# Graph layers: order of the last additions and the last tiles' tails

### Which function is being tuned?

```python
def layernorm(x): return (x - mean(x)) / sqrt(var(x) + 1e-5)        # over the 256 features

def gnn_0(h, w, W, b, src, dst):                                    # one weighted layer
    hw = h @ W
    return relu(segment_sum(hw[src] * w[:, None], dst, N) + b)

def gnn_1(x, W, b, src, dst):                                       # three hops
    out_norm = clip(out_degree, 1) ** -0.5
    in_norm = clip(in_degree, 1) ** -0.5
    h = x
    for i in range(3):
        h = h * out_norm[:, None]
        h = segment_sum(h[src], dst, N)
        h = h * in_norm[:, None]
        h = h @ W[i] + b[i]
        if i < 2:
            h = relu(h)
    return h

x = layernorm(x + gnn_0(x, edge_weight, W0, b0, src, dst))          # x: (3125, 256) f32
x = layernorm(x + gnn_1(x, W1, b1, src, dst))                       # 50000 edges, sorted by dst
```

### What was edited?

Three things are done. The additions of the last two blocks of a hop (where tile 23 has its tail inside the last unit) and that of the last block of layer 0 are made ahead of tile 23's tail. In hops 1 and 2, VectorE makes the remainders of tiles 22 and 23 and the low part of tile 21 ahead of tile 24's bias step, and ScalarE makes tile 23's middle part ahead of tile 24's high part. In the same hops VectorE, and no longer ScalarE, makes tile 24's f32 value. A wait on layer 0's tile 23 is put ahead of hop 1's first dense matmul.

```diff
--- before.py
+++ after.py
@@ -653,6 +653,14 @@
             nc.scalar.activation(norm[:, 0, :], norm[:, 0, :], ACT.Sqrt).then_inc(s_norm, 1)
             act.wait_ge(s_norm, 1)
 
+            def middle(f, m):
+                act.wait_ge(S[f]["rem"], m + 1)
+                nc.scalar.copy(hp[:, m, 1, :], vv_of(f)[:, m % 4, :]).then_inc(S[f]["mid"], 1)
+                if f == 0:
+                    nc.scalar.copy(acc[:, :, m * P:(m + 1) * P],
+                                   zcol[:, 0:1].unsqueeze(2).to_broadcast([P, HALVES, P])
+                                   ).then_inc(S[1]["clear"], 1)
+
             def tail(f, steps):
 
                 s = S[f]
@@ -664,23 +672,21 @@
                         nc.scalar.activation(sd[:, t % 4:t % 4 + 1], mv[:, t % 4, 1:2], ACT.Sqrt,
                                              bias=epsc[:, 0:1]).then_inc(s["std"], 1)
                     a = t - 1
+                    closing = 0 < f < HOPS and a == NT - 1
+                    if closing:
+                        middle(f, t - 2)
                     if not last and 0 <= a < NT:
                         act.wait_ge(s["nrm"], a + 1)
                         if a >= 4:
                             act.wait_ge(s["low"], a - 3)
                         scale = norm[:, 0, a:a + 1]
-                        nc.scalar.activation(vv[:, a % 4, :], xp[:, a % 4, :], ACT.Relu if f else ACT.Copy,
-                                             scale=scale)
+                        if not closing:
+                            nc.scalar.activation(vv[:, a % 4, :], xp[:, a % 4, :], ACT.Relu if f else ACT.Copy,
+                                                 scale=scale)
                         nc.scalar.activation(hp[:, a, 0, :], xp[:, a % 4, :], ACT.Relu if f else ACT.Copy,
                                              scale=scale).then_inc(s["vhi"], 1)
-                    m = t - 2
-                    if not last and 0 <= m < NT:
-                        act.wait_ge(s["rem"], m + 1)
-                        nc.scalar.copy(hp[:, m, 1, :], vv[:, m % 4, :]).then_inc(s["mid"], 1)
-                        if f == 0:
-                            nc.scalar.copy(acc[:, :, m * P:(m + 1) * P],
-                                           zcol[:, 0:1].unsqueeze(2).to_broadcast([P, HALVES, P])
-                                           ).then_inc(S[1]["clear"], 1)
+                    if not last and 0 <= t - 2 < NT and not closing:
+                        middle(f, t - 2)
 
             tail(0, range(NT + 2))
 
@@ -1067,6 +1073,16 @@
                 v("tt", scf[:, 2:3], scf[:, 2:3], scf[:, 0:1], ALU.mult)
                 vec.tensor_copy(scal[:, 4:5], scf[:, 2:3]).then_inc(s_path, 1)
 
+            def remainder(f, t):
+                vv, k = vv_of(f), t % 4
+                dve.wait_ge(S[f]["vhi"], t + 1)
+                vec.tensor_tensor(vv[:, k, :], vv[:, k, :], hp[:, t, 0, :], ALU.subtract).then_inc(S[f]["rem"], 1)
+
+            def low_part(f, t):
+                vv, k = vv_of(f), t % 4
+                dve.wait_ge(S[f]["mid"], t + 1)
+                vec.tensor_tensor(hp[:, t, 2, :], vv[:, k, :], hp[:, t, 1, :], ALU.subtract).then_inc(S[f]["low"], 1)
+
             def tail(f, steps):
 
                 s = S[f]
@@ -1075,6 +1091,11 @@
                 xp, vv = xp_of(f), vv_of(f)
                 for step in steps:
                     t = step
+                    closed = 0 < f < HOPS and t >= NT - 1
+                    if closed and t == NT - 1:
+                        remainder(f, t - 2)
+                        low_part(f, t - 3)
+                        remainder(f, t - 1)
                     if t < NT:
                         k = t % 4
                         dve.wait_ge(s["lin"], t + 1)
@@ -1099,6 +1120,9 @@
                         else:
                             vec.scalar_tensor_tensor(xp[:, k, :], lin_bank(f, t), norm[:, 1, t:t + 1],
                                                      b1s[:, f - 1, :], ALU.mult, ALU.add).then_inc(s["nrm"], 1)
+                            if closed:
+                                dve.wait_ge(s["nrm"], NT)
+                                v("ts", vv[:, k, :], xp[:, k, :], norm[:, 0, t:t + 1], 0.0, ALU.mult, ALU.max)
 
                     k, kb = t % 4, (t - 1) % 4
                     before = normed and 1 <= t < NT + 1
@@ -1115,18 +1139,15 @@
                     if normed and t < NT:
                         dve.wait_ge(s_dve, stats)
                         vec.bn_aggr(mv[:, k, :], bst[:, k, :]).then_inc(s["var"], 1)
-                    t = step - 2
-                    if not last and 0 <= t < NT:
-                        k = t % 4
-                        dve.wait_ge(s["vhi"], t + 1)
-                        vec.tensor_tensor(vv[:, k, :], vv[:, k, :], hp[:, t, 0, :],
-                                          ALU.subtract).then_inc(s["rem"], 1)
-                    t = step - 3
-                    if not last and 0 <= t < NT:
-                        k = t % 4
-                        dve.wait_ge(s["mid"], t + 1)
-                        vec.tensor_tensor(hp[:, t, 2, :], vv[:, k, :], hp[:, t, 1, :],
-                                          ALU.subtract).then_inc(s["low"], 1)
+                    if not last and 0 <= step - 2 < NT and not closed:
+                        remainder(f, step - 2)
+                    if not last and 0 <= step - 3 < NT and not closed:
+                        low_part(f, step - 3)
+                    if closed and step == NT:
+                        low_part(f, NT - 3)
+                        remainder(f, NT - 1)
+                        low_part(f, NT - 2)
+                        low_part(f, NT - 1)
 
             select = [
                 lambda: vec.tensor_tensor(per_block(dsel), per_block(dst), per_chunk(gbase), ALU.subtract),
@@ -1167,8 +1188,8 @@
             for b in range(UB):
                 add_gather(NU - 1, b, gst)
                 if b == HALF:
-                    tail(0, range(LATE_REST - 2, LATE_REST))
-            tail(0, range(LATE_REST, NT + 3))
+                    tail(0, [LATE_REST - 2])
+            tail(0, range(LATE_REST - 1, NT + 3))
             dve.wait_ge(s_norm, 1)
 
             dve.wait_ge(s_path, 1)
@@ -1267,7 +1288,8 @@
                 for i in range(HOP_UNITS):
 
                     def between(pair):
-                        tail_steps(tails_at(f, i, (UB - 1,) if pair else range(UB - 1)))
+                        split = UB - 2 if i == HOP_UNITS - 1 else UB - 1
+                        tail_steps(tails_at(f, i, range(split, UB) if pair else range(split)))
                         if f == 1 and pair and i in DEGREES:
                             scale(SCALED.index(DEGREES[i]))
 
@@ -1452,6 +1474,8 @@
                 def dense_tile(n):
 
                     g, t = divmod(n, NT)
+                    if n == 0 and f == 1:
+                        pe.wait_ge(prev["free"], LATE_REST)
                     if g == 0:
                         pe.wait_ge(prev["low"], t + 1)
                     if n == NT and f == 1:
```

### What does the profiler show before the change?

One profiled execution on the slowest core, in us unless ns is written; L12 is line 12 of the kernel. 1 busy time (PEld: TensorE's weight loads), 2 busy tenths in 40 slices (PEclk: granted clock), 3 DMA queues, 4 the chain that ended last, 5 costly groups with the idle time before them and its releaser, 6 DMA issues.

```text
span 1041.4 us, 19199 instructions
## 1 busy us (share of the span) xinstructions
PE 935.0 (90%) x6337; PEld 649.5 (62%) x6396; DVE 649.8 (62%) x2623; ACT 260.8 (25%) x598; POOL 750.4 (72%) x775
## 2 busy tenths in 40 slices
PE   4699999999999988888889999989999977999985
PEld 3598887777777777577634455665444654444554
DVE  8899999888888873779652213483122374122578
ACT  8433433333333320224320001262000253000001
POOL 7777777777777777777627777583777776777774
PEclk9999999999999999978889999998999999999998
DMA  5333333333333333567545555573555676555676
GB/s 152 97 98 101 100 101 101 97 103 101 100 103 102 103 103 104 154 190 221 178 154 158 160 155 150 153 229 115 159 159 157 178 238 206 164 158 158 189 233 191
DMA packets 68648, 152.86 MB, mean 147 GB/s; under 512 B 14884, under 2 KB 38670, under 8 KB 68544
## 3 DMA queue, kind: packets, MB, share of 16 engines
q0 software_dynamic: 41616, 121.49, 40.6%
q1 hardware_dynamic: 26928, 30.09, 8.6%
HBM read 130.29 MB, written 21.22 MB: 145 GB/s over the span
## 4 chain that ended last, share of the span: by engine, by line
PE 36%; POOL 25%; DVE 17%; issue 13%; DMA 8%; DVEq 1%; ACT 0%
POOL rows L537 19%; PE psA L1465 11%; PE psW L1465 8%; DMA rows<-hp_d,src 7%; POOL rows L570 6%; PE psA L1369 5%; DVE W L932 3%; PE psG L1297 2%; PE psG L1441 2%; PE psH L1441 2%; DVE A L916 2%; PE psW L1297 2%; DVE hp L960 2%; DVE hp L957 1%; PE psA L1384 1%
## 5 line engine op out<-in xcount | busy, mean ns | idle before, releaser
L537 POOL DMA_INDIRECT rows<-x_in,src x391 | 392.7, 1004 | 121.6 <-issue 116.7
L570 POOL DMA_INDIRECT rows<-hp_d,src x357 | 344.2, 964 | 147.0 <-issue 97.9
L1465 PE MATMUL psA<-A,hp 128*128 128x512 bf16 x863 | 203.0, 379 | 2.1 <-issue 0.2
L1297 PEld LDWEIGHTS psG<-W,rows 128*128 128x128 f32 x784 | 170.9, 312 | 50.8 <-DMA rows<-x_in,src 28.4
L1297 PEld LDWEIGHTS psW<-W,rows 128*128 128x128 f32 x780 | 166.5, 306 | 52.8 <-DMA rows<-x_in,src 29.1
L1297 PE MATMUL psG<-W,rows 128*128 128x32 f32 (+1 forms) x784 | 170.9, 382 | 13.9 <-DMA rows<-x_in,src 5.8
L1297 PE MATMUL psW<-W,rows 128*128 128x32 f32 (+1 forms) x780 | 165.5, 374 | 18.2 <-issue 9.3
L614 ACT CAST hp<-psA 128x400 bf16<-128x400 f32 x280 | 124.1, 496 | 227.8 <-PE psA L1323 131.5
L1465 PEld LDWEIGHTS psA<-A,hp 128*128 128x128 bf16 x900 | 82.3, 98 | 86.5 <-issue 0.4
L1369 PE MATMUL psA<-W,acc 128*128 128x256 f32 x396 | 119.8, 434 | 13.4 <-DVE acc L1210 5.4
L1210 DVE TENSOR_TENSOR acc<-acc,psG 128x128 f32 x90 | 26.0, 289 | 160.6 <-PE psG L1441 141.9
(11 more groups left out here) (163 smaller groups left out, 863.5 us busy)
## 6 DMA issues: line engine op xcount, KB each, us to landing
hp_d<-hp SPq DMA_DIRECT2D x75, 192.0 KB, 2.9
rows<-x_in,src POOLq DMA_INDIRECT x391
rows<-hp_d,src POOLq DMA_INDIRECT x357
x_d<-ring SPq DMA_DIRECT2D x25, 128.0 KB, 2.1
ring<-x_d SPq DMA_DIRECT2D x25, 128.0 KB, 3.6
ring<-x_in SPq DMA_DIRECT2D x24, 128.0 KB, 3.5
out<-ring SPq DMA_DIRECT2D x24, 128.0 KB
W<-w_in SPq DMA_DIRECT2D x1, 768.0 KB, 4.8
```

Source lines behind the costliest of these rows:

```text
L537: pool.indirect_dma_start(row_slot(p, k), None, x, bass.IndirectOffsetOnAxis(ap=src[:, u * UC + k:u * UC + k + 1], axis=0)).then_inc(S[0][ ...
L570: pool.indirect_dma_start(rows[:, row_of(n, k), :], None, hp_d[(f - 1) % 2], bass.IndirectOffsetOnAxis(ap=column, axis=0)).then_inc(r["lan ...
L1297: last = mm(share(0, b)[:, h, 0:width], row_slot(p, k)[:, h * P:(h + 1) * P], hot_w[p][:, k, 0:width], start=k == slots[0], stop=k == slot ...
L1465: last = mm(psD(g, h), hp[:, t, part, h * P:(h + 1) * P], A[:, t, g * GC:(g + 1) * GC], start=t == 0 and part == 0, stop=t == NT - 1 and p ...
```

### How fast was the old version?

| quantity | before |
|---|---|
| median of three runs | 1046.42 us |
| lowest and highest run | 1037.18 and 1050.18 us |
| the profiled execution's own time, and its span | 1043.22 us, 1041.4 us |
| mean granted TensorE clock | 0.969 |
| TensorE matmul busy | 935.0 us (90%) |
| VectorE busy | 649.8 us (62%) |
| ScalarE busy | 260.8 us (25%) |
| GpSimd busy | 750.4 us (72%) |
| chain that ended last | PE 36%, POOL 25%, DVE 17%, issue 13%, DMA 8% |

### What was expected?

The prediction took the waits at stage handovers, not busy time, as what counts: 2.2 + 0 + 0.6 + 1.1 = 3.9 us, so 1046.4 - 3.9 = 1042.5 us, range 1034.5 to 1049 us.

### What happened to the run time?

The edit saved 0.75% of the run time.

The changed kernel took 1035.82 us (median; 1033.09 to 1038.49) beside 1044.88 us of the kernel before (1037.18 to 1050.18): a ratio of 0.9925, with a 95% interval of 0.9897 to 0.9954. Beside the kernel of before once more it took 1034.67 against 1039.80 us: 0.9933 (0.9908 to 0.9958). The ratios are estimated from the runs and are not the quotients of the medians, which lie 9.1 and 5.1 us apart. So the change saves about 7 us, 0.7%, in a range of 0.4 to 1.0%. The profiled execution took 1038.49 us, with a span of 1036.7 us, and is thus 4.7 us shorter than that of before; it is the slowest of its comparison, so the traces show somewhat less than the medians.

The account below looks back on a forecast made before the run.

Parts of the forecast that it names:

- Layer 0, forecast at 2.2 us: End of layer 0: tile 23's tail fills VectorE's idle time; tile 24's product, column sums, last store come 2.2 us sooner.
- That the shift lasts through hop 1: Hop 1: TensorE leads the chain from 537 to 670 us, so layer 0's 2.2 us should last.
- End of hop 1, forecast at 0: End of hop 1: tile 24's bias step about 0.9 us later, won back by f32 value and finished remainders; 0 us.
- End of hop 2, forecast at 0.6 us: End of hop 2: about 0.8 of TensorE's 1.69 us wait goes; last store comes about 0.6 us sooner.
- End of hop 3, forecast at 1.1 us: End of hop 3: tile 23's tail, about 1.1 us of the 2.15 us wait, is saved on the path to the end.

Follow-up runs that it names:

- filled kernel: Kernel of before plus 14 matmuls of zeros ahead of TensorE's wait for layer 0's last addition: 1041.34 beside 1041.19 us, ratio 1.000.
- held one: Changed kernel plus 14 matmuls of zeros right ahead of hop 1's first dense matmul: 1040.68 us, ratio to the kernel of before 0.9993.

### Why was the prediction right, and which of its sizes were not?

The time, 1035.82 us, lies in the range of 1034.5 to 1049 us, and the change is faster, as forecast, within 2%. The saving is about 7 us (ratios 0.9925 and 0.9933, between 0.4 and 1.0%) where 3.9 us were forecast, and the sum's main term was too small. The time itself is a weak witness: the range was 14.5 us wide, since the runs of before spread over 13 us, and would have held no change at all as well. The result lies 1.3 us inside its lower end.

**The main cause** is layer 0: VectorE's last addition of 0.28 us stood behind tile 23's tail, and TensorE sat idle 3.87 us for it. With that addition alone put ahead of the tail, and the hops left as they were, the kernel took 1036.57 beside 1041.19 us, a ratio of 0.9959 (0.9942 to 0.9976). With the reordering in the hops alone it took 1040.65, 0.9996 (0.9980 to 1.0013).

**Layer 0, forecast at 2.2 us: the term that was mis-sized.** The prediction took VectorE's 2.17 us wait for tile 24's product as what could be won, with all the work behind it merely shifted. The shift came, about as sized: the wait is gone, and tile 24's weights start 2.37 us sooner behind the last gathered product in four of the five traces with the addition ahead, and 3.39 in the first trace of the changed kernel. But the work behind it also got shorter. After the idle 3.87 us the granted clock was 0.50 (1.2 GHz) from 528 to 532 us; tile 24's weights took 2.07 us and the stretch of column sums 8.30. After the change the granted clock there is 1.00, and they take 1.13 and 6.37 us. So hop 1's first dense matmul starts 7.91 us behind the last gathered product instead of 14.17. With the layer's part alone it is 8.92: 5.25 us less, of which the order gives 2.37 and the shorter work 2.87. The kernel's time fell by 4.3 us (2.5 to 6.0) with that part alone. That the wait lowered the clock was shown by giving TensorE 14 matmuls of zeros during it in the kernel of before: the wait for the addition ended at the same distance, and the weights took 1.13 us. In both traces in which TensorE idled 3.87 us they took 2.07 us, in the six others 1.13. "TensorE: Matmul & The Clock Gate" of the Trainium skill, in Part 1 on the clock gate, says that the default state is throttled and activity releases it. The trace agrees: 0.50 behind the wait of 3.87 us, 1.00 behind one of 0.48.

**That the shift lasts through hop 1: right.** In the trace of before, GpSimd's last long wait for TensorE in hop 1 ends 135.52 us behind the first dense matmul, and after the change it is 135.52 as well. With that matmul held back about 3 us in the changed kernel, all else early, the kernel took 1040.68 beside 1034.67 us: the gain was gone.

**What stays open** is how layer 0's 4.3 us divide between order and clock. One microsecond at the end for each at the start of hop 1's dense work, with the reordering in the hops counted as nothing, lies inside the interval of every run but one. That one is the kernel of before with the matmuls in the wait: it started its dense work 2.9 us sooner, which would be a ratio of 0.9972, and measured 1.000 (0.9983 to 1.0018). By the medians, the changed kernel lost 6 us for 3 us of holding, and no more when held 6 us (0.9985, 0.9962 to 1.0009). A cost of some 3 us that added matmuls have elsewhere would fit the filled kernel and the changed one held 3 us, but not the one held 6 us, and the traces do not settle it: outside the stretch from the last gathered product to the first dense matmul the filled kernel took 1030.4 us, and before 1027.2, but the held one 1026.8, and the changed one 1027.7 and 1028.8. Single executions differ there by up to 8.7 us, and that is too coarse to say why.

**End of hop 1, forecast at 0: right, and the delay came as forecast.** Tile 24's bias step starts 2.44 us behind tile 23's instead of 1.52, since VectorE now waits for ScalarE's high part; the 0.9 us of delay were forecast. It is won back, as forecast, though no run takes apart what the f32 value made on VectorE and the finished remainders give of it: 7.90 us from tile 23's bias step to the next hop's first gather, against 7.82; in the other traces it is 7.89 to 7.93 with the reordering in the hops, and 7.44 and 8.04 without.

**End of hop 2, forecast at 0.6 us: right in the trace.** TensorE's wait fell from 1.69 to 0.89 us (0.8 was forecast) and the later order costs 0.27, so 0.5 us. The four other traces with the part show the same 0.9 us.

**End of hop 3, forecast at 1.1 us: the wait is right, the saving isn't shown.** The wait fell by 1.25 us, from 2.15 to 0.90. (In the five traces with this part it is 0.90 three times, and 1.64 and 1.66; in the three without, 2.04 to 2.91.) In the profiled execution tile 24's weights took 2.08 us behind it, at 1.2 GHz, which left 0.3; with the reordering in the hops alone they took 1.13. Both hop ends together, 1.7 us, lie inside the interval that this reordering alone measured (2.1 us saved to 1.4 us lost), as does nothing at all.

### What carries over to other kernels?

Look for a short operation that stands behind a long one in an engine's program while another engine waits for it: here an addition of 0.28 us behind a tail of some 2.4 us. When the waiting engine is TensorE, read the granted clock and the durations behind the wait before sizing it, for what follows may be slow because of the wait: here 3.87 us of idling lay ahead of 3 us that the next two steps took too long, though how much of those 3 us reached the end stayed open. And a reordering that fills one engine's wait by making it wait for another (tile 23's remainder ahead of tile 24's bias step) can come out at nothing, as at the end of hop 1.

### What did the runs show of the hardware?

- TensorE's low clock isn't tied to the long wait alone. In the changed kernel the granted clock was 0.57 from 520 to 524 us, where its longest wait just before was 1.84 us, and tile 24's weights in hop 3 ran at 1.2 GHz behind a wait of 0.90 us. In the run with the reordering in the hops alone the same weights, behind the same wait, took 1.13 us.
- GpSimd issues a hop's 119 gathers in 148.6 to 149.8 us in hops 2 and 3 of every trace, about 1.26 us each, whatever else changed. From hop 2's first gather on, executions differ behind a hop's last gather: by 12.1 to 14.8 us to the next hop's first at the end of hop 2, and by 10.9 to 14.6 us to the end of the span in hop 3.
- At the end of hop 2 this goes with TensorE's clock. In the three traces in which one or both of the weights between hop 2's last gather and tile 24's took 1.93 to 2.06 us (granted clock 0.51 from 866 to 870 us in the filled kernel), hop 3's first gather came 13.58, 14.35 and 14.84 us behind the last; in the five in which they took 1.11 us, 12.1 to 12.8. No run forced the clock there, so it is not shown to be the cause.
